# Two gates of the first recurrent job computed ahead of the last tile's gates

## What was changed

The products of gates I and G of the first job (p = 2, step 0, group 0), which go to banks 0 and 1, are issued by TensorE in its step NT + 3, ahead of the last tile's `first_gates`. They wait for two weights, for the first two tiles' low parts, for `ahatT_ready` (bank 0) and for the last `u2_ready` (bank 1). The job itself then starts with its third gate, and ScalarE counts two more products before it reads the last tile's gates. The order of the work on the other engines stays.

```diff
             def first_gates(t):                       # ScalarE
                 for k, g in enumerate([I_, G_, O_]):
                     at_least(act, hid_ready if g == O_ else c_ready, t)
-                    act.wait_ge(gate_done, 3 * t + k + 1)
+                    act.wait_ge(gate_done, 3 * t + k + 1 + (2 if isinstance(t, int) and t == NT - 1 else 0))
...
+            def first_job_gate(gt):                   # TensorE
+                job = first_job()
+                n = GB * windows(2)
+                split_product(ps[:, gt, 0:n], 1, gt, positions(h_hi, job.g, 2, 0), positions(h_lo, job.g, 2, 0),
+                              True, True).then_inc(gate_done, 1)
+
             def convolutions(i, first, last):
+                if isinstance(i, int) and i == NT + 3:
+                    pe.wait_ge(w_ready, 2)
+                    pe.wait_ge(hid_lo_ready, 2)
+                    pe.wait_ge(ahatT_ready, 1)
+                    first_job_gate(I_)
+                    pe.wait_ge(u2_ready, NT)
+                    first_job_gate(G_)
                 if last >= 4:
                     first_gates(i - 4)
...
             def lstm_products(job, buffers_used):
                 (p, s), g, q = STAGES[job.k], job.g, job.q
                 n, m_ih = GB * windows(p), 2 * p - 3
-                for gt in gate_order(s):
+                begun = 2 if isinstance(job.number, int) and job.number == first_job().number else 0
+                for gt in gate_order(s)[begun:]:
```

## The computation

```python
h = relu(einsum('ts,bsh->bth', adj, x @ Wg0 + bg0))
h = relu(einsum('ts,bsh->bth', adj, h @ Wg1 + bg1))
for p in range(1, 5):
    nw = T // p
    wins = h[:, :nw * p, :].reshape(B * nw, p, H)
    last = lstm_last(Wih[p-1], Whh[p-1], bih[p-1], bhh[p-1], wins)   # gates i, f, g, o
    h = h.at[:, arange(nw) * p + p - 1, :].set(last.reshape(B, nw, H))
```

## Baseline

| | |
|---|---|
| time, median of 3 runs | 430.68 us |
| profiled execution | 429.96 us |
| its span in the trace | 428.2 us |
| PE (TensorE) busy | 406.3 us, 95% |
| ACT (ScalarE) busy | 319.3 us, 75% |
| DVE (VectorE) busy | 300.9 us, 70% |
| POOL (GpSimd) busy | 221.4 us, 52% |
| share of PE in the chain that ended last | 66% |

### Profiler output for the unedited kernel

How to read it: one execution, slowest core, us unless ns; L and a number is a source line. 1 busy time by engine, 2 the same in 40 slices (tenths; PEclk the granted TensorE clock), 3 DMA queues, 4 the chain that set the end, 5 groups by cost and what they waited for, 6 DMA issues and landing times.

```text
span 428.2 us, 8694 instructions
## 1 busy us (share of the span) xinstructions
PE 406.3 (95%) x2399; PEld 334.4 (78%) x2399; DVE 300.9 (70%) x847; ACT 319.3 (75%) x634; POOL 221.4 (52%) x242
## 2 busy tenths in 40 slices
PE   7999999998999999999999999999699999889984
PEld 6878888876688888999999999999577765443363
DVE  5889999876665555664456666556868889767766
ACT  4787788687877776786678787777478888869554
POOL 3466666688665555565454568787644555210000
PEclk9999999999999999999999999999999999999999
DMA  5910000000000000000000000000000000000027
GB/s 170 393 66 1 0 0 0 1 2 0 2 0 0 0 1 0 2 0 2 0 2 0 0 2 0 3 0 2 1 2 1 2 1 0 0 2 0 0 88 305
DMA packets 4059, 11.23 MB, mean 26 GB/s; under 512 B 832, under 2 KB 1216, under 8 KB 3648
## 3 DMA queue, kind: packets, MB, share of 16 engines
q1 hardware_dynamic: 4032, 10.90, 6.8%
HBM read 6.71 MB, written 4.19 MB: 25 GB/s over the span
## 4 chain that ended last, share of the span: by engine, by line
PE 66%; issue 11%; DVE 11%; ACT 6%; POOL 3%; DMA 1%; ACTq 0%; SPq 0%; POOLq 0%; DVEq 0%
PE ps L1059 17%; PE ps L1061 16%; PE ps L1060 16%; PE ps L1053 11%; PE ps L1079 3%; ACT f_in L586 2%; PE ps L1166 2%; DMA X<-x 1%; DVE st L732 1%; ACT gates L715 1%; DVE st L993 1%; DVE X L974 1%; PE ps L1210 1%; ACT gates L593 1%; ACT ps L608 1%
## 5 line engine op out<-in xcount | busy, mean ns | idle before, releaser
L593 ACT ACTIVATE gates<-ps,lstm_bias 128x512 f32<-128x512 f32 (+2 forms) x264 | 141.3, 569 | 49.8 <-PE ps L1061 46.3
L1059 PE MATMUL ps<-h_hi,w_hi 128*128 (+3 forms) x264 | 85.7, 325 | 1.2 <-ACT gates L593 0.9
L1060 PE MATMUL ps<-h_lo,w_hi 128*128 (+3 forms) x264 | 83.6, 317 | 0.0
L1061 PE MATMUL ps<-h_hi,w_lo 128*128 (+3 forms) x264 | 83.5, 316 | 0.0
L1059 PE MATMUL ps<-rec_hi,w_hi 128*128 (+3 forms) x240 | 80.1, 334 | 2.3 <-DVE rec_lo L804 2.3
L910 DVE TENSOR_TENSOR gates<-gates,ps 128x336 f32<-128x336 f32 (+2 forms) x64 | 33.2, 519 | 68.2 <-ACT ps L608 68.2
L1061 PE MATMUL ps<-rec_hi,w_lo 128*128 (+3 forms) x240 | 78.9, 329 | 0.0
L1060 PE MATMUL ps<-rec_lo,w_hi 128*128 (+3 forms) x240 | 78.7, 328 | 0.0
L523 POOL TENSOR_TENSOR rec_lo<-gates,rec_hi 128x256 fp32r<-128x256 f32 (+5 forms) x48 | 44.6, 929 | 26.5 <-DVE rec_hi L914 26.5
L462 POOL TENSOR_TENSOR rstd<-var_eps,mhalf 128x4 f32<-128x4 f32 x32 | 32.4, 1013 | 43.5 <-ACT f_in L586 24.6
L1059 PEld LDWEIGHTS ps<-h_hi,w_hi 128*128 128x128 f32 x264 | 49.9, 189 | 6.4 <-issue 2.2
(11 more groups left out here) (108 smaller groups left out, 757.4 us busy)
## 6 DMA issues: line engine op xcount, KB each, us to landing
out<-X SPq DMA_DIRECT2D x6, 512.0 KB, 2.7
X<-x SPq DMA_DIRECT2D x2, 1024.0 KB, 11.9
c<-lstm_w SPq DMA_DIRECT2D x1, 1280.0 KB, 8.1
X<-x SPq DMA_DIRECT2D x4, 256.0 KB, 4.3
X<-x SPq DMA_DIRECT2D x2, 512.0 KB, 4.3
out<-X SPq DMA_DIRECT2D x4, 256.0 KB, 2.1
c<-lstm_w SPq DMA_DIRECT2D x2, 256.0 KB, 4.9
graph_sb<-graph SPq DMA_DIRECT2D x1, 256.0 KB, 4.9
```

The source lines that it names most:

```text
L593: nc.scalar.activation(dst, ps[:, k_bank, 0:n], func, bias=bias).then_inc(done, 1)
L1059: nc.tensor.matmul(out_at, weight(0, m)[:, w], hi, start=start, stop=False)
L1060: nc.tensor.matmul(out_at, weight(0, m)[:, w], lo, start=False, stop=False)
L1061: return nc.tensor.matmul(out_at, weight(1, m)[:, w], hi, start=False, stop=stop)
```

## A guess before measuring

Before TensorE's start at 115.89 the chain of waits from the last tile's gates was taken as the bound, not TensorE. 1.04 + 1.48 - 0.1 = 2.4 us on 430.68 gave 433.1 us, range 431.7 to 434.2.

## On the chip

The edit cost 0.64% of the run time.

The changed kernel is slower: 431.69 us against 429.59 us, medians of 22 runs each and 2.1 us apart. The ratio of the times, which is taken over the single runs and is not the quotient of the medians, is 1.0064 with a 95% interval of 1.005 to 1.0078; on 429.59 us that is 2.7 us (2.1 to 3.4).

What follows compares the result with a forecast made beforehand.

Steps and rivals of the forecast that it cites:

- a chain without slack: From the last tile's gates on ScalarE (102.67) over GpSimd's cell product (104.12) to TensorE's start at 115.89, without a pause.
- The wait for the graph: TensorE, ahead of the last tile's gates, idles from 101.61 to about 102.65 until VectorE writes the scaled graph: 1.04 us.
- The order: Six products on TensorE ahead of the last tile's gates take 1.48 us; 0.1 us comes off for the gates' first product.
- the moved products give nothing back: The six products TensorE saves behind the chain lie in time in which it waits anyway, so they return nothing.
- a delay at the head passes through whole: The whole chain from the last tile's gates to TensorE's start at 115.89 moves by what its head moves.
- The way out that the prediction named: VectorE and GpSimd operations behind the delayed head run with less contention, giving back 1.4 us: about 431.7 us.
- The call of slower by over 0.5%: Whole kernel slower by over 0.5%: chance 0.62, with the forecast sum only just above that bound.

## Review

### Why the prediction was right

**The main cause.** The change delays the first product of the last tile's gates, the head of a chain without slack through ScalarE, GpSimd and VectorE. Measured from the start of VectorE's low part of that tile, in an execution with the full clock there, this product started 2.55 us later than before, GpSimd's cell product 2.45 us later, and TensorE's first product behind ScalarE's last wait 2.42 us later (17.45 us instead of 15.03). With that last product TensorE enters the stretch in which it is the limit. From the low part to that product is called the passage below. The delay has two parts, and each was run alone: TensorE's wait for the scaled graph, put into the kernel before with no product moved, lengthened the passage by 0.99 us; the six products ahead of the gates, with the graph written early so that nothing waits for it, lengthened it by 1.44 us. Together they make 2.43. Whole times are too coarse for this sum: by their ratios the two parts come to 2.4 us each, with intervals of 1.5 to 3.3 and 1.5 to 3.5, and the whole change to 2.7.

**The wait for the graph** was forecast at 1.04 us, from the end of VectorE's low part to the end of its scaling of the graph, with a weight cast between them. It measured 0.99. With the graph written ahead of the low part, in a stretch in which VectorE was idle, the six products ran in TensorE's idle stretch, the passage took 15.02 us, and the kernel 429.70 us against 429.35 before (ratio 1.0014, 0.9998 to 1.0029): the loss went from the passage, and the whole times agree with that.

**The order**, the six products ahead of the gates, was forecast at 1.48 us, less 0.1 because the gates' first product no longer follows an idle engine. It measured 1.44.

**That the moved products give nothing back** held. With the graph written early, where the products cost nothing, the passage was no shorter than before (15.02 us against 15.03): ScalarE reads the last tile's gates first, so products ready sooner only make TensorE wait longer for ScalarE later (0.76 us at the next such wait in that run, against 0.19 before).

**That a delay at the head passes through whole** held too. An accidental dose showed it best: 20 small products that nobody reads, put into the idle stretch of the changed kernel, overran it and started the six products 103.62 - 101.88 = 1.74 us later than without them; the passage grew from 17.45 to 19.19 us, by 1.74. That is 4.16 us more than before, and the whole kernel took 4.2 us more (433.33 us against 429.13, medians). The way out that the prediction named, less contention behind the delayed head giving 1.4 us back, did not occur.

**The level.** The prediction of 433.1 us, with a range from 431.7 to 434.2, stood on a median of 430.68 us from three runs; 22 runs of the same kernel have a median of 429.59. The difference was sized well (2.4 us forecast, 2.1 by the medians and 2.7 by the ratio), but the absolute time of 431.69 us came out 1.4 us below the forecast, at the very edge of the range, and 1.1 of that is the base. The call of slower by over 0.5% was as narrow as the prediction said: the ratio is 1.0064, its interval begins at 1.005, and 2.42 us on 429.59 are 0.56%.

**What it did not see** is the clock. In one profiled execution of the changed kernel the granted clock fell to half, 1.2 GHz, behind 2.53 us of idling, and the passage took 1.60 us more than in another execution with 2.49 us of idling and a full clock. That is not the main cause: with the idle stretch filled by 10 small products TensorE idled 0.29 us, ran at full clock, and the passage was still 2.46 us longer than before. How much the falls add on average stays open. The ratio of the changed kernel to the one before is 1.0064 and 1.0071 in two sets of runs and 1.0052 with the 10 small products; the estimate from these is 0.5 to 0.8 us, which is not clear of the noise.

Nor is it shown that the longer idle stretch is what makes the clock fall. A mean clock of 0.992 or less came in 12 of 36 runs with the long idle stretch (10 of 28 of the changed kernel, 2 of 8 with the wait alone) and in 6 of 79 without it (2 of 45 of the kernel before, 2 of 7 with the six products held until the low part is there, 1 of 12 with the graph early, 1 of 6 and none of 9 with 20 and 10 small products). That points to the idle stretch. But the mean does not tell where the clock fell: in seven of eight traces, that of the kernel before among them, it fell as well near 310 us, where nothing was changed. Where it fell in runs without a profile is not known.

### What to carry to other kernels

Before moving work into an idle stretch of an engine, look for what the moved work itself waits for: a wait in an engine's queue holds back what the engine does behind it, here the head of the critical chain (0.99 us for the wait alone). In a stretch in which the engine is not the limit, work that it does early is worth something only if its reader would read it earlier; here the reader's order stayed, and the best that came of it was nothing (15.02 us against 15.03). Where two parts of a change may share a loss, run each alone and measure them over the same passage between two fixed events of the trace: here passages that should agree did so within 0.05 us at full clock, while whole times moved by a microsecond with the clock. A mean clock is no measure of one place; look at the clock in windows.

### What the runs showed of the hardware that was not expected

- The granted clock was 0.50 from 104 to 106 us in one execution, behind 2.53 us of idling, and stayed at 1.00 behind 2.49 us in another execution of the same kernel. Behind 2.1 us of idling near 310 us it fell in seven of eight traced executions (0.72 from 308 to 314 us in the kernel before) and stayed at 1.00 in the eighth. So the length of the idle stretch alone did not decide it. At half clock, products of 512 columns start 0.43 us apart instead of 0.23. The Trainium skill, "TensorE: Matmul & The Clock Gate", section on the HAM clock gate, gives the two levels as 1.2 and 2.4 GHz; the trace agrees with 0.50 and 1.00.
- A call of a small product (128 columns, float32, not the split form) shows as two instructions: 20 calls gave 40 that took 4.63 us, and 10 gave 20 that took 2.40 us, so about 0.12 us an instruction and 0.23 us a call.
